# A double normalisation computed as one, and weight halves moved within its phase

### What does this kernel compute?

```python
def _layernorm(x, axis=-1, eps=1e-05):             # the caller's
    m = jnp.mean(x, axis=axis, keepdims=True)
    v = jnp.var(x, axis=axis, keepdims=True)
    return (x - m) / jnp.sqrt(v + eps)

def _L2_xattn_ref(x, context, ln_gamma, ln_beta, w_q, w_kv, w_out, b_out, gate):
    def _layernorm(x, gamma, beta, eps=1e-05):     # its own
        mu = jnp.mean(x, axis=-1, keepdims=True)
        var = jnp.mean(jnp.square(x - mu), axis=-1, keepdims=True)
        return (x - mu) * jax.lax.rsqrt(var + eps) * gamma + beta
    xn = _layernorm(x, ln_gamma, ln_beta)
    q = (xn @ w_q).reshape(B, SQ, NUM_HEADS, DIM_HEAD)
    ...

x = x + jnp.tanh(g_xattn[2]) * _L2_xattn_ref(_layernorm(x, axis=-1), ctx_1024, ...)
```

### Which lines change?

The two normalisations of layer 2 become one phase with the combined divisor: another factor and another offset in the operation that makes the divisor's square. The copy of the rows in `stacks` and its statistics are gone. In this one phase ScalarE makes the high halves of the weights ahead of the normalisation, and VectorE makes the low halves behind it.

```diff
-    def layer_norm(second=None, halves=False, rows=False):
+    def layer_norm(double=False, halves=False, rows=False):
...
-        xn1 = stacks.tile[:, 0:B * D].rearrange("p (b d) -> p b d", d=D)
-        src = xn1 if second == "second" else X[:]
-        st = stats2 if second == "second" else stats
-        keep = second == "first"
+        src, st = X[:], stats
...
-            dve.tensor_scalar(t[5], t[4], 1.0 / D, LN_EPS, ALU.mult, ALU.add)
+
+            factor, offset = ((1.0 + LN_EPS) / D, LN_EPS * LN_EPS) if double else (1.0 / D, LN_EPS)
+            dve.tensor_scalar(t[5], t[4], factor, offset, ALU.mult, ALU.add)
...
-                if keep:
-                    dve.wait_ge(ln_dve, base_v + STEPS + g + 1)
-                    dve.wait_ge(ln_act, group0 + g + 1)
-                    for k in range(4):
-                        b = g * 4 + k
-                        dve.bn_stats(stats2[:, bass.ds(b, 1), :], xn1[:, bass.ds(b, 1), :])
...
-                elif second == "second":
+                elif double:
                     act.activation(dst, PS[par][:], ACT.Identity, scale=gamma, bias=beta).then_inc(ln_stored, 1)
...
             if l == 2:
-                phases.append(merge(layer_norm("first"), first))
-                phases.append(merge(layer_norm("second"), split_att_weights()))
+                split = split_att_weights()
+                norm = merge(merge(layer_norm(double=True), first), dict(vector=split["vector"]))
+                phases.append(merge(dict(scalar=split["scalar"]), norm))
```

More of the change, by code:

```diff
@@ L164, in body @@
     stats = sb("stats", [128, B, 6], F32)
-    stats2 = sb("stats2", [128, B, 6], F32)
     ln_small = sb("ln_small", [128, 10, B], F32)
@@ L297, in layer_norm @@
         low0 = ln_uses.get("low", 0)
-        if not keep:
-            ln_uses["turned"] = turn0 + NG4
+        ln_uses["turned"] = turn0 + NG4
         if halves:
@@ L307, in place @@
                 return b, xn_rows[:, b:b + 1, :]
-            return b, (xn1[:, bass.ds(b, 1), :] if keep else xn[:, par, k:k + 1, :])
+            return b, xn[:, par, k:k + 1, :]
         def vector(dve):
@@ L327, in group @@
                 dve.wait_ge(ln_pool, group0 + g + 1)
-                if not keep and not rows:
+                if not rows:
                     wait(dve, ln_turned, turn0 + g - 1)
@@ L358, in tensor @@
         def tensor(pe):
-            if keep:
-                return
             def group(g, par):
```

### What does the profiler show before the change?

One profiled execution on the slowest core, in us unless ns is written; L12 is line 12 of the kernel. 1 busy time (PEld: TensorE's weight loads), 2 busy tenths in 40 slices (PEclk: granted clock), 3 DMA queues, 4 the chain that ended last, 5 costly groups with the idle time before them and its releaser, 6 DMA issues. The chain is left out here.

```text
span 1848.8 us, 50176 instructions
## 1 busy us (share of the span) xinstructions
PE 1476.3 (80%) x17632; PEld 1032.3 (56%) x17647; DVE 1188.5 (64%) x2804; ACT 1167.2 (63%) x2291; POOL 968.9 (52%) x934
## 2 busy tenths in 40 slices
PE   4698997599975999579649999999865599945886
PEld 2366664355543666335337888888722366634664
DVE  4466764677765877466667777777545587756332
ACT  3366677455554999567657777777553499962432
POOL 3366676144444889435544444444412488964553
PEclk7899997699986999579869999999967699955999
DMA  5322220000003332010000000000002333131110
GB/s 149 81 61 62 64 60 9 6 1 1 1 14 87 96 96 60 1 46 1 5 1 3 2 3 3 3 3 3 2 7 104 90 95 94 45 92 33 43 51 16
DMA packets 75666, 73.58 MB, mean 40 GB/s; under 512 B 10580, under 2 KB 69434, under 8 KB 75204
## 3 DMA queue, kind: packets, MB, share of 16 engines
q1 hardware_dynamic: 72340, 64.50, 12.1%
q0 software_dynamic: 3120, 6.30, 1.2%
HBM read 40.23 MB, written 25.62 MB: 36 GB/s over the span
## 5 line engine op out<-in xcount | busy, mean ns | idle before, releaser
L1213 POOL TENSOR_TENSOR work<-work 128x512 f16<-128x512 f32 x384 | 435.3, 1161 | 151.5 <-ACT work L1051 143.7
L1125 DVE TENSOR_REDUCE work<-bank 128x4 f16<-128x512 f32 x384 | 257.3, 690 | 67.2 <-PE bank L970 64.8
L1050 ACT ACTIVATE work<-bank 128x512 f16<-128x512 f32 x384 | 242.9, 633 | 86.6 <-PE bank L982 80.0
L1051 ACT ACTIVATE work<-bank 128x512 f32<-128x512 f32 x384 | 243.8, 635 | 0.0
L785 POOL TENSOR_TENSOR work<-work 128x512 f16<-128x512 f32 x128 | 147.8, 1160 | 177.4 <-ACT work L652 176.2
L1633 POOL TENSOR_TENSOR work<-work 128x512 f16<-128x512 f32 x112 | 129.8, 1161 | 188.8 <-ACT work L1627 187.7
L1571 PE MATMUL bank<-xnT,stacks 128*128 128x512 f16 x744 | 189.1, 384 | 6.8 <-DVE work L1645 4.0
L970 PE MATMUL bank<-stacks 128*128 128x512 f16 x384 | 149.6, 392 | 31.2 <-DMA stacks<-in_k_rows 21.2
L997 PE MATMUL bank<-stacks,work 128*128 128x9 f16 x1536 | 152.5, 168 | 8.7 <-POOL work L1213 6.7
L354 POOL TENSOR_TENSOR ln_small<-ln_small,minus_half 128x4 f32<-128x4 f32 x72 | 73.6, 1023 | 148.7 <-DVE ln_small L323 148.7
L982 PE MATMUL bank<-work,stacks 128*128 128x128 f16 x1536 | 150.7, 221 | 1.0 <-ACT work L1051 0.4
(11 more groups left out here) (283 smaller groups left out, 3907.5 us busy)
## 6 DMA issues: line engine op xcount, KB each, us to landing
heads<-work SPq DMA_DIRECT2D x144, 128.0 KB, 2.4
stacks<-heads SPq DMA_DIRECT2D x192, 96.0 KB
work<-ctxT SPq DMA_DIRECT2D x24, 256.0 KB, 3.5
X<-in_x SPq DMA_DIRECT2D x4, 512.0 KB, 6.7
stacks<-in_ctx SPq DMA_DIRECT2D x4, 512.0 KB, 6.3
W_ffn<-in_F_up SPq DMA_DIRECT2D x1, 2048.0 KB, 7.6
W_ffn<-in_F_down SPq DMA_DIRECT2D x1, 2048.0 KB, 11.7
rows<-X SPq DMA_DIRECT2D x1, 2048.0 KB, 8.8
```

The costliest lines, as they stand in the source:

```text
L1050: act.activation(Phi[:, quad, :], ps[:], ACT.Exp, scale=scale)
L1051: act.activation(P32[:, quad, :], ps[:], ACT.Exp, scale=scale).then_inc(s["exp_done"], 1)
L1125: dve.tensor_reduce(dst, PS[quad % 2][:].rearrange("p (h k) -> p h k", h=4), AX, ALU.max).then_inc(s["max_done"], 1)
L1213: pool.tensor_tensor(Plo[:, quad, :], P32[:, quad, :], Phi[:, quad, :], ALU.subtract).then_inc(s["plo_pool"], 1)
```

### How fast was the old version?

| what | before |
|---|---|
| time, median of three runs | 1850.63 us (1849.74 to 1851.54) |
| the profiled execution's own time | 1850.84 us |
| its span in the profile | 1848.8 us |
| mean granted TensorE clock | 0.885 of full speed |
| busy share of the span: PE, DVE, ACT, POOL | 80%, 64%, 63%, 52% |
| 913.0 to 930.3 us (17.3 us): busy PE, DVE, ACT, POOL | 0.00, 13.34, 7.02, 9.37 us; clock 0.50 |
| 930.3 to 952.0 us (21.7 us): the same | 8.78, 10.33, 15.32, 9.40 us; clock 0.50 |
| 960 to 990 us, the start of the wide attention | PE busy 22.95 of 30 us; clock 0.94 |

### Did it help?

The edit saved 1.1% of the run time.

| what | before | changed |
|---|---|---|
| time, median of four runs | 1851.09 us (1849.74 to 1853.31) | 1831.09 us (1829.28 to 1832.07) |
| ratio to before, 95% interval | | 0.9889 (0.9874 to 0.9904) |
| the profiled execution's own time | 1850.84 us | 1830.33 us |
| its span in the profile | 1848.8 us | 1828.5 us |
| mean granted TensorE clock | 0.885 | 0.887 |

The account below looks back on a forecast made before the run. Where the change acts, only latency was taken to bound the kernel, each phase ending with its slowest engine. The phase's end moving from 951.86 to about 931.25 us gave 1850.6 - 20.6 = 1830.0 us, range 1827 to 1833.5 us.

Parts of the forecast that it names:

- The change removes the first phase whole: Ahead of the attention: the first normalisation phase, with its intermediate rows, their statistics and a meeting, goes, 17.37 us.
- the combined divisor costs nothing: In the remaining normalisation phase: only two constants change in an operation that runs anyway, so no time is added.
- The high halves run while ScalarE waits for GpSimd's first roots: At the phase's head: 2.94 us of ScalarE weight work precede its first normalising operation, where it waited for reciprocal roots.
- make the normalisation 0.2 us late: At ScalarE's first normalising operation: free at about 916.0 us instead of 915.81 us, 0.2 us late, passed on to VectorE.
- The last normalising operation of VectorE ends 13.5 us into the phase: In the remaining phase: its end at 943.76 us moves 17.37 us forward and 0.2 us back, to 926.6 us.
- Two products of one column, the low halves and the scaling follow, 4.65 us in all: VectorE at the phase's end: products 0.4 us together, low halves 3.50 us without waiting for ScalarE, scaling 0.75 us.
- the phase ends 20.6 us sooner: The phase ahead of the attention ends at about 931.25 us in place of 951.86 us, 20.6 us sooner.
- All of it reaches the end, on a clock of 1.00: Behind the phase: the attention is the same work at clock 1.00, so the whole 20.6 us reaches the kernel's end.
- The clock kept at 0.885 through the attention, 1870 us: The 310 us from 990 us on take 40 us longer, kernel 1870 us; slower by over 0.2% had chance 0.01.

### Why was the prediction right?

I forecast 1830.0 us, in a range of 1827 to 1833.5 us, and it measured 1831.09 us. The main cause of the gain is that a whole phase is gone, which held the first normalisation and the new statistics of its rows, between two meetings of all engines and with TensorE idle. By itself (one normalisation, weight halves left in their old place) this shortened the stretch ahead of the attention from 38.87 to 21.18 us, 17.7 us, and the kernel from 1852.20 to 1833.41 us. The second cause is the high halves of the weights at the head of the phase. By itself (both normalisations kept) it shortened the stretch to 34.73 us, 4.1 us, and the kernel to 1846.33 us. With both the stretch is 17.53 us, 21.34 us less; the two parts alone add up to 21.8 us. Of the 0.5 us between, some 0.3 us are VectorE's two column products, which are on the path again once it no longer waits for ScalarE's halves (927.36 to 927.62 us). The kernel's times are less exact than the stretches: by them the parts gave 18.8 and 5.9 us, and the whole change 20.0 us and, a second time, 21.8 us (1851.63 to 1829.80 us).

Point by point:

- The change removes the first phase whole, and the combined divisor costs nothing. Right: I took 17.37 us from the distance of the two phases' first operations, and the part alone measured 17.7 us. The operation with the new constants took 0.18 us, as before.
- The high halves run while ScalarE waits for GpSimd's first roots, and make the normalisation 0.2 us late. Right in the main, wrong in the 0.2 us: ScalarE's first normalising operation starts 2.80 us into the phase with the halves ahead of it and 2.81 us with them behind. They begin 0.06 us ahead of VectorE's first operation, and the next operation starts 0.09 us before their recorded end. This hangs on how the engines leave the meeting: with one more normalisation in a phase ahead, ScalarE was the last to end that phase, its halves began 0.10 us after VectorE's first operation, and its first normalising operation came 2.95 us into the phase, 0.15 us late.
- The last normalising operation of VectorE ends 13.5 us into the phase. It ended at 13.12 us (927.44 - 914.32), and at 13.14 us with the halves behind, so this step was 0.4 us too long: half of it is the delay that did not come, the other half is the trace that I took it from, in which the same operation ended 13.32 us into its phase.
- Two products of one column, the low halves and the scaling follow, 4.65 us in all, and the phase ends 20.6 us sooner. From the end of VectorE's last normalising operation to the end of the scaling it took 931.77 - 927.44 = 4.33 us: the two products took 0.31 us and not 0.4 us, and most of these operations start 0.08 or 0.09 us before the recorded end of the one ahead, which a sum of durations leaves out. The phase ended 17.45 us after its start where I had 18.2 us. So the saving was 21.34 us, not 20.6 us, an error of 0.7 us on the safe side.
- All of it reaches the end, on a clock of 1.00. It held for this kernel: behind the phase, both kernels take 896.9 and 896.7 us. It was less sure than I wrote. With one more normalisation added to the changed kernel, 16.04 us by the trace, the kernel grew by 10.5 us only: the attention was 2.8 us and the token mix (the feed-forward part behind it) 2.75 us shorter. The clock in the attention's first 12 us was 0.82 in place of 0.71, and it stayed at 1.00 at the attention's end, where the same 279 matmuls took 20.65 us in place of 22.29 us at 0.92. What I named as a danger in one direction, TensorE's clock, moves a few us in either. For the attention's first 12 us, the same program in all kernels, the traces show 85 matmuls in both traces of the changed kernel, 93 in that of the kernel before and 105 with the added normalisation. The Trainium skill (TensorE: Matmul & The Clock Gate, Part 1: The HAM clock gate) says that the number of matmuls done on the low clock differs between runs of one kernel, and that the ramp costs below 1% of a typical kernel's span. The counts here differ between kernels and not between the two traces of one; the 5.5 us are 0.3% of the span, but as a difference between two traces, and no run here shows the whole price of the low clock.
- The clock kept at 0.885 through the attention, 1870 us: it did not come. With 17 us less of rest ahead of it TensorE was still granted 1.00 from 967.85 to 1288.57 us.

The mechanism held, and the closeness of the number is in part luck. The phase gave 0.7 us more than the 20.6 us that I forecast, and the kernel's median 20.0 us. The profiled execution of the changed kernel reached the phase 1.25 us later than that of the kernel before, through the same work, a difference of the run that took more than this back. The stages behind the phase could also have come out some us shorter, as they did with the added normalisation; in the traces of the kernel before and of the changed one they happened to agree. My sum held no term for either.

### What carries over to other kernels?

Between two meetings of all engines, a short phase costs the stretch it stands in its whole length, whatever the busy times in it: this length can be read off the trace as the distance between the first operations of the phase and of the next, and it was right to 0.3 us here (17.37 us read, 17.7 us gained). Work that another engine waits for, and that needs nothing of the phase, belongs at its head, where its engine waits anyway: 2.95 us of ScalarE moved from the tail into such a wait took 3.65 us off the phase and delayed it by nothing, or by 0.15 us where ScalarE came late through the meeting. When an end-to-end difference is some us away from the stretch that was changed, compare the stages behind it, by length and granted clock, before looking for a cause in the edit.

### What did the runs show of the hardware that was not expected?

The same downstream work came out in two lengths. The token mix with its normalisation, 112 matmuls and the same other work, took 79.7 to 79.9 us in five traces (clock 0.72 to 0.74) and 76.6 and 77.0 us in two (clock 0.78). The attention took 386.2 to 386.8 us in six traces and 383.9 us in one. The 2.8 us of the attention lie at both of its ends: 1.15 us ahead of its last 279 matmuls, with the clock at 0.82 in place of 0.71 in the first 12 us, and 1.64 us in these 279, with the clock at 1.00 in place of 0.92. In the other six traces the clock of the attention's last 30 us was 0.94. Whole runs spread as well: the kernel with both normalisations and the halves first took 1844.48 us in one run, at a mean clock of 0.886, and 1850.09 us in another, at 0.881. Which stages make up that spread is not shown, and which of its two lengths a stage takes was not traced to anything in the kernels.
